# Attention over 16 wavelengths: the row-maximum broadcast one wavelength later, and 1536 instead of 1408 VectorE columns in the heads that carry FFN work

## The chip, the cores and the metric

The kernel runs on 1 core of one Trainium2 chip. The metric is the device time of one execution in microseconds (us), lower is better. Before the change it is 6897.66 us, the median of 3 runs (6896.25 to 6899.0).

## The reference

One transformer layer over x of 4 x 1024 x 128, float32. Attention has 16 heads of 8 columns. Every head is computed at 16 "wavelengths": the same scores, multiplied by another factor, go through a softmax of their own, and the 16 outputs are added with weights.

```
def wl_step(acc, wl):                       # 16 times
    cpm, iw = wl
    m = cpm[None, :, None, None]
    Qw = Q * m
    Kw = K * m
    scores = jnp.einsum('bhqd,bhkd->bhqk', Qw, Kw) * SCALE
    scores = scores * jnp.cos(KERR * scores * scores)
    attn = jax.nn.softmax(scores, axis=-1)
    out = jnp.einsum('bhqk,bhkd->bhqd', attn, V)
    return (acc + out * iw, None)
...
x = _layernorm(x + attention(x))
x = _layernorm(x + ffn(x))     # router, top 2 of 8 experts + identity, 128 -> 512 -> 128
```

## The kernel before

**Units of work.** There are 64 heads (4 batches of 16), each with 16 waves (wavelengths, `at` or w = 0 to 15 in the code). One wave of one head is the exponential of 1024 x 1024 scores, laid out as 128 partitions x 8192 columns (8 blocks `kt` of 1024). The scores lie in `scores` and don't depend on the wave; the wave enters as the `scale` of the exponential.

**ScalarE** computes exp of a wave into one of two slots of `ring` (L608): all 8192 columns of an even wave, and of an odd wave all but the last `cols` columns. `cols` is EARLY_COLS = 1536 in heads 0 to 15 and LATE_COLS = 1408 in heads 16 to 63. It waits for `slot_free`: TensorE must have finished with the wave two before. Every second head from 17 on has one exp for the router, a Gelu over 4096 columns and two table loads between its waves 3 and 4 (L638 to L641).

**VectorE** computes the exponential of the last `cols` columns of each odd wave in six instructions. `exponents` (L863, L866, L867) makes the power of two (`vpower`) and a mantissa, `polynomials` (L872, L873, L875) makes `vprobs`. A block b of a head belongs to wave 2b+1. `blocks_of` sets the order: at odd `at` the exponents, at even `at` the polynomials of block (at+3)//2, so a block is ready about three waves before it is used. Beside that VectorE takes the row maxima of the next head (`reduce_max` L838, two tiles at each of at = 0 to 3), adds the broadcast maxima to a row of the next head's q (`set_row` L842), copies the next head's shifted scores out of PSUM (`copy_scores` L848, two tiles at each of at = 6 to 9), copies the sums of a group of waves from `pv` (`copy_numer` L888, at = 2, 5, 8, 11, 13, 15), and normalises (L895, L897, L900).

**TensorE** multiplies each wave with the values (`weigh_values`: L711 for ScalarE's columns, L718 and L726 for VectorE's). Behind the wave it does the work of the same `at`: `transpose_numer` (L736, needs the copy of VectorE), `max_tile` (L660), `broadcast_rowmax` (L668, eight small matmuls that need all eight row maxima), `shifted_tile` (L679, needs `set_row`, and for later tiles the copy of the tile two before, since `sc` in PSUM has two buffers). All engines run their own program in order; only semaphores tie them.

**FFN.** From head 16 on, a pair of heads carries one tile of 128 tokens through projection, norm, router and FFN of an earlier batch. The first head of a pair ("part 1", even heads) has the projection, the norm, the router and the first FFN matmuls (`tile_slice` L768, `copy_hidden` L933, at = 12 to 15); the second ("part 2", odd heads) has the Gelu and the second FFN matmuls. In part 1 VectorE's first tile step at at = 5 (L914, L915) waits for a transpose of TensorE (L745).

Of the kernel before, what the change touches and what calls it, by code (L numbers as in the profile page):

```python
# [76 lines left out]
WAVES = tuple(range(1, W, 2))  # L77
BLOCKS = len(WAVES)
VBUFS = 2
EARLY_COLS, LATE_COLS = 1536, 1408  # L80
VCOLS = max(EARLY_COLS, LATE_COLS)
VTILES = 2
assert VCOLS <= VTILES * S - HALF
# [9 lines left out]
def build(nc, x, wq, bq, wk, bk, wv, bv, wo, bo, pm, iw, rw, rb, w1, w2, out):  # L93
# [9 lines left out]
    with ctx:  # L103
# [543 lines left out]
        def max_tile(pe, m, t, slot_read=None):  # L647

            if t == 0:
                pe.wait_ge(qk_loaded, QK_LOADS * (m + 1))  # L650
            if t >= 2:
                pe.wait_ge(sc_free, USES * m + t - 1)
            elif t == 0 and not (isinstance(m, int) and m == 0):
                pe.wait_ge(sc_free, USES * m)
            if slot_read is not None:
                pe.wait_ge(*slot_read)
            for half in range(2):
                first = (2 * (t % 2) + half) * (P // GROUPS)
                cols = slice(half * HALF, (half + 1) * HALF)
                last = nc.tensor.matmul(slot_of(t)[:, cols], head_q[first:first + D, t * P:(t + 1) * P],  # L660
                                        head_k[first:first + D, cols], start=True, stop=True)
            last.then_inc(sc_full, 1)

        def broadcast_rowmax(pe, m):

            pe.wait_ge(sc_free, USES * m + KT)
            for t in range(KT):
                last = nc.tensor.matmul(slot_of(ROW_USE)[:, t * P:(t + 1) * P], rowmax[:, t:t + 1].to_broadcast([P, P]),  # L668
                                        ident[:, :], start=True, stop=True)
            last.then_inc(sc_full, 1)  # L670

        def shifted_tile(pe, m, k):

            use = ROW_USE + 1 + k
            pe.wait_ge(sc_free, USES * m + max(use - 1, ROW_USE + 1))
            for half in range(2):
                first = (2 * (k % 2) + half) * (P // GROUPS)
                cols = slice(half * HALF, (half + 1) * HALF)
                last = nc.tensor.matmul(slot_of(use)[:, cols], head_k[first:first + ROWS, k * P:(k + 1) * P],  # L679
                                        head_q[first:first + ROWS, cols], start=True, stop=True)  # L680
            last.then_inc(sc_full, 1)
# [48 lines left out]
        def transpose_numer(pe, n, f):  # L730
            if f % 2 == 0:
                pe.wait_ge(tr_read, NF // 2 * n + f // 2 + START)
            pe.wait_ge(pv_read, NF * n + f + 1)
            for blk in range(4):
                at = (f % 2) * 4 + blk
                last = nc.tensor.matmul(tr[:, 0, at * 2 * VC:(at + 1) * 2 * VC], numer[:, blk * P:(blk + 1) * P],  # L736
                                        fold[:, :], start=True, stop=True)
            last.then_inc(tr_full, 1)
# [3 lines left out]
        def tile_attention(pe, i):  # L742
            pe.wait_ge(tile_in, 32 * (i + 1))
            pe.wait_ge(tile_logits_made, i + START)
            nc.tensor.transpose(tr[:, 1, 0:P], tile_att[:, :], ident[:, :]).then_inc(tile_attT_ready, 1)  # L745

        def tile_projection(pe, i):
            pe.wait_ge(tile_attT_made, i + 1)
            nc.tensor.matmul(tr[:, 1, P:2 * P], tile_attT[:, :], wo_sb[:, :], start=True, stop=True).then_inc(tile_y, 1)

        def tile_transpose(pe, i):
            pe.wait_ge(tile_x1_made, i + 1 + START)
            nc.tensor.transpose(tr[:, 1, 2 * P:3 * P], tile_x1[:, :], ident[:, :]).then_inc(tile_x1T_ready, 1)
# [30 lines left out]
        def head_products(pe, n, tile_no=None, part=0, more=True, carried=True, cols=LATE_COLS):  # L784

            buf = 1 if part == 2 else 0
            for at in range(W):
                weigh_values(pe, n, buf, at, cols)  # L790
                if at == 0:
                    if carried:
                        transpose_numer(pe, n - 1, NF - 1)
                elif FILL_OF[at] != FILL_OF[at - 1]:
                    transpose_numer(pe, n, FILL_OF[at - 1])
                if more:
                    if at == 0 and tile_no is not None:
                        max_tile(pe, n + 1, 0, (tile_hidden_copied, 4 * tile_no + 3) if part == 2 else None)
                        max_tile(pe, n + 1, 1, (tile_hidden_copied, 4 * tile_no + 4) if part == 2 else (tile_added, tile_no + START))
                    elif at < 4:  # L800
                        max_tile(pe, n + 1, 2 * at)
                        max_tile(pe, n + 1, 2 * at + 1)
                    elif at == 4:
                        broadcast_rowmax(pe, n + 1)
                    elif 6 <= at < 10:
                        shifted_tile(pe, n + 1, 2 * (at - 6))
                        shifted_tile(pe, n + 1, 2 * (at - 6) + 1)
                if tile_no is not None and part == 1:
                    if at == 5:
                        tile_attention(pe, tile_no)  # L810
                    elif at == 9:
                        tile_projection(pe, tile_no)
                    elif at == 11:
                        tile_transpose(pe, tile_no)
                    elif at == 13:
                        tile_router(pe, tile_no)
                    if at >= 12:
                        tile_slice(pe, tile_no, n + 1, at - 12)
                if tile_no is not None and part == 2 and 10 <= at < 14:
                    tile_part_two(pe, tile_no, n + 1 if more else n, at - 10)  # L820
# [19 lines left out]
        def set_row(dve, m):  # L840
            dve.wait_ge(sc_full, USES * m + ROW_USE + 1)
            nc.vector.scalar_tensor_tensor(head_q[:, :], sc[:, ROW_USE % 2, :], row_sign[:, 0:1], head_q[:, :],  # L842
                                           ALU.mult, ALU.add).then_inc(sc_free, 1)
# [33 lines left out]
        def blocks_of(dve, n, at, cols, more, ahead):  # L877
            block, step = (at + 3) // 2, exponents if at % 2 else polynomials
            if block < BLOCKS:
                step(dve, n, block, cols)  # L880
            elif more:
                step(dve, n + 1, block - BLOCKS, cols if ahead is None else ahead)
# [73 lines left out]
        def vector_head(dve, n, i=None, part=0, then=None, more=True, carried=True, cols=LATE_COLS, ahead=None):  # L956

            for at in range(W):  # L960
                if at == 1 and carried:
                    normalise(dve, n - 1, NF // 2 - 1)
                if at == 3 and carried:
                    sum_wavelengths(dve, n - 1)
                if at in (6, 12):
                    normalise(dve, n, at // 6 - 1)
                if at + 1 == W or FILL_OF[at] != FILL_OF[at + 1]:
                    copy_numer(dve, n, FILL_OF[at])
                if more:
                    if at < 4:  # L970
                        reduce_max(dve, n + 1, 2 * at)
                        reduce_max(dve, n + 1, 2 * at + 1)
                    elif at == 5:
                        set_row(dve, n + 1)
                    elif 6 <= at < 10:
                        if at == 6:
                            dve.wait_ge(probs_ready, W * n + START)
                        copy_scores(dve, n + 1, 2 * (at - 6))
                        copy_scores(dve, n + 1, 2 * (at - 6) + 1)
                if at in TILE_SLOTS and part == 1:  # L980
                    tile_part_one_vector(dve, i, TILE_SLOTS.index(at), then)
                if at >= 12 and part == 1:
                    copy_hidden(dve, i, at - 12)
                if at in (12, 13) and part == 2:
                    add_experts(dve, i, at - 12, then)
                blocks_of(dve, n, at, cols, more, ahead)
                if at == 4 and part == 2:
                    tile_gates(dve, i, then)
                if at == 15 and part == 2:
                    tile_finish(dve, i, then)  # L990
# [542 lines left out]
```

## Time and profile before

| | before |
|---|---|
| median of 3 runs | 6897.66 us |
| the profiled execution | 6897.99 us |
| its span from first to last instruction | 6896.4 us |
| ScalarE busy | 6691.7 us (97%) |
| VectorE busy | 6084.2 us (88%) |
| TensorE matmul busy | 6018.8 us (87%) |
| time that the profile's page gives to ScalarE's own work on the chain that ended last | 52% |
| DMA moved | 149.98 MB, mean 22 GB/s |

The profiled execution is 0.33 us above the median. A busy share is an average over the span; which engine a wait ends on has to be read from the timeline of a head. The eight-column timeline merges instructions of one line that follow one another on one engine, with their count.

### The profile page before, as it was taken

The page shows a single profiled execution, that of the slowest core. Times are in us where ns is not written, and L with a number is a line of the kernel's source. Part 1 is how long each engine was busy: PE and PEld are TensorE (multiplying, and loading weights), DVE is VectorE, ACT ScalarE, POOL GpSimd, SP SyncE. Part 2 cuts the span into 40 slices and gives each one's busy share as a digit, 9 for nine tenths or more (in the row PEclk, how much of TensorE's full clock was granted, in tenths as well). Part 3 has the DMA queues.
Part 4 walks back from the last instruction along what each step waited for, and adds up shares of the span by engine and source line. Part 5 has one row for each costly group of instructions (what it writes and reads, how often), then busy time and mean ns, then how long its engine had stood idle before and what let it go on. Part 6 is the DMA issues. An engine that isn't in the chain of part 4 may idle for free.

```text
span 6896.4 us, 124337 instructions
## 1 busy us (share of the span) xinstructions
PE 6018.8 (87%) x48836; PEld 2412.3 (35%) x48836; DVE 6084.2 (88%) x6972; ACT 6691.7 (97%) x1209; POOL 178.7 (3%) x244
## 2 busy tenths in 40 slices
PE   7888888888888888888888898988888888988888
PEld 3222222222333333333333333333333333333336
DVE  7889989988999889999889999899988899998883
ACT  6999999999999999999999999999999999999993
POOL 0000000000000000000000000000000000000000
PEclk8999999999999999999999999999999999999999
DMA  2000000000101001010010010110110100100100
GB/s 61 3 5 4 4 4 5 5 3 5 30 26 30 18 29 30 16 30 22 28 30 24 22 31 18 29 30 16 30 30 20 30 24 22 30 18 29 30 16 35
DMA packets 60392, 149.98 MB, mean 22 GB/s; under 512 B 11168, under 2 KB 27424, under 8 KB 59680
## 3 DMA queue, kind: packets, MB, share of 16 engines
q1 hardware_dynamic: 52960, 136.89, 6.5%
q0 software_dynamic: 2816, 3.68, 0.8%
q8 instruction: 437, 7.16, 0.4%
q10 hardware_dynamic: 4160, 2.10, 0.1%
q14 instruction: 19, 0.16, 0.0%
HBM read 132.14 MB, written 10.49 MB: 21 GB/s over the span
## 4 chain that ended last, share of the span: by engine, by line
ACT 52%; PE 19%; issue 15%; DVE 8%; ACTq 5%; DVEq 0%; SPq 0%; DMA 0%
ACT ring L608 51%; PE pv L711 13%; ACTq L605 4%; DVE rowmax L838 3%; DVE ring L873 1%; DVE vprobs L872 1%; ACT tile_h L640 1%; PE sc L668 1%; PE tr L1322 1%; PE sc L1312 1%; PE pv L726 1%; PE sc L660 1%; PE sc L679 1%; ACTq L606 1%; PE tr L736 0%
## 5 line engine op out<-in xcount | busy, mean ns | idle before, releaser
L608 ACT ACTIVATE ring<-scores 128x6784 f32<-128x6784 f32 (+2 forms) x1023 | 6477.1, 6427 | 35.2 <-PE pv L726 21.8
L711 PE MATMUL pv<-ring,vh 128*32 128x512 f32 (+1 forms) x30464 | 3919.0, 614 | 746.8 <-ACT ring L608 740.3
L711 PEld LDWEIGHTS pv<-ring,vh 128*32 128x32 f32 x30464 | 989.9, 113 | 3185.0 <-issue 1877.9
L718 PE MATMUL pv<-vpower,vlast 128*32 128x512 f32 (+1 forms) x3072 | 881.9, 566 | 0.0
L875 DVE SCALAR_TENSOR_TENSOR vprobs<-ring,vprobs 128x1408 f32<-128x1408 f32 (+1 forms) x512 | 849.1, 1658 | 17.5
L872 DVE SCALAR_TENSOR_TENSOR vprobs<-ring,vprobs 128x1408 f32<-128x1408 f32 (+1 forms) x512 | 845.4, 1651 | 8.0
L873 DVE SCALAR_TENSOR_TENSOR ring<-ring 128x1408 f32<-128x1408 f32 (+1 forms) x512 | 845.0, 1650 | 0.0
L838 DVE TENSOR_REDUCE rowmax<-sc 128x1 f32<-128x1024 f32 x512 | 599.8, 1212 | 184.6 <-PE sc L660 184.6
L848 DVE COPY scores<-sc 128x1024 f32<-128x1024 f32 (+1 forms) x512 | 600.6, 1214 | 8.1 <-PE sc L679 7.4
L726 PE MATMUL pv<-vprobs,vlast 128*32 128x512 f32 (+1 forms) x3072 | 531.2, 566 | 0.0
L863 DVE TENSOR_SCALAR vprobs<-scores,scales_log 128x1408 int32<-128x1408 f32 (+2 forms) x512 | 491.9, 961 | 7.6 <-DVE tile_z L915 5.4
L866 DVE TENSOR_SCALAR ring<-vprobs 128x1408 int32<-128x1408 int32 (+1 forms) x512 | 470.2, 918 | 17.6
L736 PEld LDWEIGHTS tr<-fold,numer 128*128 128x128 f32 x3072 | 371.7, 191 | 323.2 <-issue 321.5
L867 DVE TENSOR_SCALAR vpower<-vprobs 128x1408 int32<-128x1408 int32 (+1 forms) x512 | 462.2, 903 | 0.0
L736 PE MATMUL tr<-fold,numer 128*128 128x64 f32 x3072 | 424.3, 281 | 0.8 <-DVE numer L888 0.8
L888 DVE COPY numer<-pv 128x512 f32<-128x512 f32 x384 | 263.2, 685 | 169.5 <-PE pv L726 165.1
L660 PE MATMUL sc<-kt_,qt 8*128 8x512 f32 x2048 | 340.7, 645 | 9.7 <-DVE rowmax L838 9.4
L679 PE MATMUL sc<-qt,kt_ 9*128 9x512 f32 x2048 | 304.2, 645 | 3.1 <-DVE scores L848 1.7
L718 PEld LDWEIGHTS pv<-vpower,vlast 128*32 128x32 f32 x3072 | 277.8, 110 | 3.2
L726 PEld LDWEIGHTS pv<-vprobs,vlast 128*32 128x32 f32 x3072 | 129.3, 110 | 306.4 <-issue 306.4
L895 DVE RECIPROCAL recip<-tr 128x48 f32<-128x48 f32 (+1 forms) x192 | 80.7, 420 | 159.6 <-PE tr L736 159.5
L668 PE MATMUL sc<-ident,rowmax 128*128 128x128 f32 x1024 | 138.9, 292 | 77.3 <-DVE rowmax L838 77.3
(163 smaller groups left out, 2626.3 us busy)
## 6 DMA issues: line engine op xcount, KB each, us to landing
tile_w<-in_L_ffn_w SPq DMA_DIRECT2D x192, 512.0 KB, 3.9
qt<-q_scratch SPq DMA_DIRECT2D x256, 36.0 KB
kt_<-k_scratch SPq DMA_DIRECT2D x256, 36.0 KB
ring<-in_L_ffn_w SPq DMA_DIRECT2D x2, 2048.0 KB, 10.6
ring<-in_L_attn_x ACTq DMA_DIRECT2D x4, 512.0 KB, 6.9
q_scratch<-ring SPq DMA_DIRECT2D x4, 512.0 KB, 4.0
k_scratch<-ring SPq DMA_DIRECT2D x4, 512.0 KB, 4.9
v_scratch<-ring SPq DMA_DIRECT2D x4, 512.0 KB, 4.8
```

Of the source, the lines that this page charges most:

```text
L608: nc.scalar.activation(ring[:, i % SLOTS, 0:cols], scores[:, bass.ds(n % 2, 1), :, :].rearrange("p o k s -> p (o k s)")[:, 0:cols], ACT.Ex ...
L711: last = nc.tensor.matmul(sums(g, begin, min(end, edge)), vh[:, buf, kt, window], ring[:, w % SLOTS, begin:min(end, edge)], start=(first a ...
L718: nc.tensor.matmul(sums(g, begin, end), vlast[:, buf, kt - KT + VTILES, 0, window], vpower[:, at, begin - edge:end - edge], start=False, s ...
L726: last = nc.tensor.matmul(sums(2 * qh + kt % 2, begin, end), vlast[:, buf, kt - KT + VTILES, 1, window], vprobs[:, at, begin - edge:end - ...
L736: last = nc.tensor.matmul(tr[:, 0, at * 2 * VC:(at + 1) * 2 * VC], numer[:, blk * P:(blk + 1) * P], fold[:, :], start=True, stop=True)
L838: nc.vector.tensor_reduce(rowmax[:, t:t + 1], sc[:, t % 2, :], axis=AX.X, op=ALU.max).then_inc(sc_free, 1)
L848: nc.vector.tensor_copy(scores[:, bass.ds(m % 2, 1), k, :].rearrange("p o s -> p (o s)"), sc[:, use % 2, :]).then_inc(sc_free, 1)
L863: nc.vector.tensor_scalar(bits, score, scales_log2[:, bass.ds(WAVES[block] * H + m % H, 1)], BITS_AT_ZERO, ALU.mult, ALU.add).then_inc(vex ...
L866: nc.vector.tensor_scalar(mant.bitcast(I32), bits, MANTISSA, ONE, ALU.bitwise_and, ALU.bitwise_or).then_inc(vexp_step, 1)
L872: nc.vector.scalar_tensor_tensor(probs, mant, EXP2_GAMMA, probs, ALU.add, ALU.mult).then_inc(vexp_step, 1)
L873: nc.vector.scalar_tensor_tensor(mant, mant, EXP2_ALPHA, mant, ALU.add, ALU.mult).then_inc(vexp_step, 1)
L875: nc.vector.scalar_tensor_tensor(probs, mant, EXP2_BETA, probs, ALU.add, ALU.mult).then_inc(vexp_step, 1)
```

## The change

Two things. `LATE_COLS` becomes 1536, so in heads 16 to 63 ScalarE leaves 1536 instead of 1408 columns of each odd wave to VectorE. The boundary then falls on a multiple of 512, so TensorE's split of one 512-column matmul in two (128 + 384) disappears there. And, in all heads, TensorE issues `broadcast_rowmax` behind wave 5 instead of behind wave 4, while VectorE runs `set_row` at at = 5 behind its `exponents` instead of ahead of them (and, in part 1 heads, also behind the tile step).

```
-EARLY_COLS, LATE_COLS = 1536, 1408
+EARLY_COLS, LATE_COLS = 1536, 1536
...
                     elif at < 4:
                         max_tile(pe, n + 1, 2 * at)
                         max_tile(pe, n + 1, 2 * at + 1)
-                    elif at == 4:
+                    elif at == 5:
                         broadcast_rowmax(pe, n + 1)
...
-                    elif at == 5:
-                        set_row(dve, n + 1)
...
                 blocks_of(dve, n, at, cols, more, ahead)
+                if more and at == 5:
+                    set_row(dve, n + 1)
```

TensorE in a part 1 head with FFN, waves 4 to 6, before: the broadcast (L668) stands ahead of wave 5, and the wave has a 128-column and a 384-column piece.

```order
L711 MATMUL pv<-ring,vh 32x512 x16
L666 REGISTER_ALU
L668 MATMUL sc<-ident,rowmax 128x128 x8
L703 REGISTER_ALU
L711 MATMUL pv<-ring,vh 32x512 x11
L711 MATMUL pv<-ring,vh 32x128
L715 ISA
L718 MATMUL pv<-vpower,vlast 32x384
```

The same place after: wave 5 comes first, then the broadcast, then the transpose of the tile (L745), then wave 6.

```order
L711 MATMUL pv<-ring,vh 32x512 x11
L715 ISA
L718 MATMUL pv<-vpower,vlast 32x512
...
L726 MATMUL pv<-vprobs,vlast 32x512 x3
L666 REGISTER_ALU
L668 MATMUL sc<-ident,rowmax 128x128 x8
L743 REGISTER_ALU
L745 MATMUL tr<-ident,tile_att 128x128
L703 REGISTER_ALU
L711 MATMUL pv<-ring,vh 32x512 x16
```

The broadcast has moved behind wave 5 and stands between it and the tile's transpose, for which VectorE waits.

VectorE at at = 5 of a part 1 head, before: `set_row` (L842) stands right behind `copy_numer` (L888).

```order
L888 COPY numer<-pv 128x512
L841 REGISTER_ALU
L842 SCALAR_TENSOR_TENSOR qt<-sc,row_sign,qt 128x1024
L912 ISA
L914 COPY tile_attT<-tr 128x128
L915 TENSOR_TENSOR tile_z<-tile_x,bo_sb 128x128
L405 ISA
L863 ISA
L863 TENSOR_SCALAR vprobs<-scores,scales_log 128x1408
L865 ISA
L866 TENSOR_SCALAR ring<-vprobs 128x1408
L867 TENSOR_SCALAR vpower<-vprobs 128x1408
```

After:

```order
L888 COPY numer<-pv 128x512
L912 ISA
L914 COPY tile_attT<-tr 128x128
L915 TENSOR_TENSOR tile_z<-tile_x,bo_sb 128x128
L405 ISA
L863 ISA
L863 TENSOR_SCALAR vprobs<-scores,scales_log 128x1536
L865 ISA
L866 TENSOR_SCALAR ring<-vprobs 128x1536
L867 TENSOR_SCALAR vpower<-vprobs 128x1536
L841 REGISTER_ALU
L842 SCALAR_TENSOR_TENSOR qt<-sc,row_sign,qt 128x1024
```

`set_row` is now the last of the group; the three instructions of `exponents` and the tile step run ahead of it.

## Rows read from the trace of the kernel before

**Rows 1.** Page, part 1: engine, busy us (share of the span), instructions.

```profile
PE 6018.8 (87%) x48836; PEld 2412.3 (35%) x48836; DVE 6084.2 (88%) x6972; ACT 6691.7 (97%) x1209; POOL 178.7 (3%) x244
```

**Rows 2.** Groups by line and form, ScalarE: busy us, mean ns | idle before, releaser.

```profile
L608 ACT ACTIVATE ring<-scores 128x8192 f32<-128x8192 f32 x391 | 2748.6, 7030 | 11.9 <-PE pv L711 11.5
L608 ACT ACTIVATE ring<-scores 128x6784 f32<-128x6784 f32 x384 | 2248.2, 5855 | 3.6 <-PE pv L726 2.2
...
L608 ACT ACTIVATE ring<-scores 128x6656 f32 x120 | 689.2, 5744 | 18.7 <-PE pv L726 18.7
```

**Rows 3.** Groups by line and form, VectorE's polynomials and exponents at 1408 and 1536.

```profile
L875 DVE SCALAR_TENSOR_TENSOR vprobs<-ring,vprobs 128x1408 f32<-128x1408 f32 x384 | 624.1, 1625 | 13.1
...
L863 DVE TENSOR_SCALAR vprobs<-scores,scales_log 128x1408 int32<-128x1408 f32 x384 | 362.5, 944 | 7.4 <-DVE tile_z L915 5.4 <-PE pv L726 1.2
...
L875 DVE SCALAR_TENSOR_TENSOR vprobs<-ring,vprobs 128x1536 f32<-128x1536 f32 x128 | 225.0, 1758 | 4.4
...
L863 DVE TENSOR_SCALAR vprobs<-scores,scales_log 128x1536 int32 x112 | 113.2, 1011 | 0.0
```

**Rows 4.** Timeline of TensorE, head 9 (no FFN): start, us, instruction, count [idle before].

```profile
1032.37 2.05 PE L668 MATMUL sc<-ident,rowmax 128*128 128x128 f32 x16 [2.93 <-DVE rowmax L838]
```

**Rows 5.** Timeline of ScalarE, the same head, waves 7 and 8.

```profile
1038.97 12.68 ACT L608 ACTIVATE ring<-scores 128x6656 f32 x2 [1.48 <-PE pv L726]
```

**Rows 6.** Timeline of VectorE, the same head, at = 3 to 6.

```profile
1029.97 2.34 DVE L838 TENSOR_REDUCE rowmax<-sc 128x1 f32<-128x1024 f32 x2
...
1040.27 0.68 DVE L888 COPY numer<-pv 128x512 f32<-128x512 f32 x1
...
1042.07 1.01 DVE L863 TENSOR_SCALAR vprobs<-scores,scales_log 128x1536 int32 x1
...
1044.86 0.45 DVE L895 RECIPROCAL recip<-tr 128x48 f32<-128x48 f32 x1
```

**Rows 7.** Timeline of VectorE, head 32 (part 1): at = 0, 5, 6, 11.

```profile
3399.92 2.35 DVE L838 TENSOR_REDUCE rowmax<-sc 128x1 f32<-128x1024 f32 x2 [1.81 <-PE sc L660]
...
3431.26 0.68 DVE L888 COPY numer<-pv 128x512 f32<-128x512 f32 x1
...
3436.88 0.46 DVE L895 RECIPROCAL recip<-tr 128x48 f32<-128x48 f32 x1 [0.43 <-PE tr L736]
...
3470.65 0.68 DVE L888 COPY numer<-pv 128x512 f32<-128x512 f32 x1
```

**Rows 8.** Timeline of TensorE, head 32, behind waves 6 and 12, and wave 15.

```profile
3436.77 1.14 PE L679 MATMUL sc<-qt,kt_ 9*128 9x512 f32 x8
3437.91 2.35 PE L711 MATMUL pv<-ring,vh 128*32 128x512 f32 x21
...
3473.75 1.10 PE L736 MATMUL tr<-fold,numer 128*128 128x64 f32 x8
...
3489.71 2.35 PE L711 MATMUL pv<-ring,vh 128*32 128x512 f32 x21
```

**Rows 9.** Timeline of ScalarE, head 32, waves 8 and 15.

```profile
3437.76 7.02 ACT L608 ACTIVATE ring<-scores 128x8192 f32<-128x8192 f32 x1
...
3482.72 5.84 ACT L608 ACTIVATE ring<-scores 128x6784 f32<-128x6784 f32 x1
```

**Rows 10.** Timeline of VectorE, head 34 (part 1), at = 0.

```profile
3611.95 2.35 DVE L838 TENSOR_REDUCE rowmax<-sc 128x1 f32<-128x1024 f32 x2 [3.50 <-PE sc L660]
```

**Rows 11.** Timeline of TensorE, wave 0 of head 34, wave 4 of heads 33 and 35.

```profile
3604.48 5.34 PE L711 MATMUL pv<-ring,vh 128*32 128x512 f32 x32 [2.42 <-ACT ring L608]
...
3527.32 6.54 PE L711 MATMUL pv<-ring,vh 128*32 128x512 f32 x32 [6.76 <-ACT ring L608]
...
3737.93 5.35 PE L711 MATMUL pv<-ring,vh 128*32 128x512 f32 x32 [6.77 <-ACT ring L608]
```

**Rows 12.** Windows: us, busy (count) of PE, PEld, DVE, ACT, POOL, granted clock, DMA, GB/s.

```profile
3527.00:3534.00 7.00, 6.67 (x33) 1.60 (x34) 6.83 (x9) 6.02 (x2) 0.00 (x0) 0.56 0.01 2
...
3437.00:3442.00 5.00, 5.00 (x48) 1.60 (x44) 4.93 (x6) 5.00 (x2) 0.00 (x0) 1.00 0.02 3
```

## The prediction

> **What bounds the kernel now.** I read the busy shares first: ScalarE is busy 97% of the span [rows 1]. Next, ScalarE's exponentials by form: in 1023 instructions its idle time ahead of them is 11.9 + 3.6 + 18.7 us and a little more [rows 2]. So the time is ScalarE's work, plus the few places where a wait reaches it, plus start and tail, which the change doesn't touch. The 18.7 us fall on the odd waves of the heads without FFN, all "<-PE L726": TensorE was late with a wave. The timeline says why. In head 9 TensorE is idle for 2.93 us, waiting for the last row maximum, before the broadcast of 2.05 us [rows 4]; only then comes wave 5, and ScalarE, which needs wave 5 to be done, stands 1.48 us at wave 7 [rows 5]. Broadcast end to ScalarE's release (1034.42 to 1038.97) also says that a wave of 1536 columns costs TensorE 4.5 us. The 120 instructions are 15 heads, and 18.7 / 1.48 = 12.6, so 12 or 13 of them look like this.
>
> VectorE is the engine to fear. In head 32 it waits 1.81 us at at = 0 [rows 7], then works without a gap to speak of to at = 11; only 0.43 us at at = 6 stand between. Its lateness, not its 88% average, decides what the larger blocks cost.
>
> **The change part by part.**
>
> ScalarE's smaller share. 384 instructions of 6784 columns at 5855 ns become 6656 columns at 5744 ns [rows 2]: 384 x 0.111 = 43 us less. ScalarE is what bounds, so all of it counts: -43.
>
> Broadcast behind wave 5. TensorE no longer waits for the row maximum ahead of wave 5, and the 2.05 us of the broadcast go behind it, where TensorE has room: wave 5 is done about 4.55 us after ScalarE hands it over, and ScalarE's wave 6 takes 7.02, so 2.4 us are free for 2.05. The waits of odd waves, 18.7 + 3.6 = 22.3 us [rows 2], vanish: -22. The 11.9 us ahead of even waves are another thing: the Gelu stands between waves 3 and 4 of part 2 heads, TensorE idles 6.8 us, and its wave 4 then takes 6.54 us in head 33, 5.35 us in head 35 [rows 11]. In the first case the granted clock is 0.56 of 2.4 GHz, mostly the 1.2 GHz level, against 1.00 in a stretch without such idle time [rows 12]. This stays. Which of the two cases a pair gets will shift with its length, between 0 and 24 pairs at about 1 us: 0 to 24 us against 12 now. I take 14: +2.
>
> VectorE's larger blocks. A polynomial instruction goes from 1625 to 1758 ns, an exponent instruction from 944 to 1011 [rows 3]: 3 x 0.133 = 0.4 us per even `at`, 3 x 0.067 = 0.2 per odd one, 4.8 us per head, 230 us over 48 heads. None of it lies on ScalarE's path as such. Its cover is VectorE's waiting, 6896 - 6084 = 812 us in all [rows 1]. But from at = 0 to 11 of a part 1 head it is 0.43 us [rows 7], so lateness builds up inside the head.
>
> TensorE's two pieces (128 and 384) become one 512. That is at most some 0.1 us off an odd wave, on an engine that waits; I count nothing.
>
> `set_row` behind the exponents. This adds the new wait. TensorE needs `set_row` for its first shifted tile, behind wave 6; behind that tile are queued the second one, wave 7 and all else. `set_row` now ends where the whole group of at = 5 ended before. On SyncE the loads of the next head wait for the last shifted tile, which moves by 2 us at most of the 100 it has; GpSimd waits for whole heads. Both: 0.
>
> - Heads without FFN. In head 9 that end is 1044.86 [rows 6], before it was 1042.07. TensorE would do the two tiles by 1044.9 + 1.14 = 1046.05, and wave 7 by 1050.55. ScalarE, without its stall, ends wave 8 at 1038.97 + 12.68 - 1.48 = 1050.17: it would stand 0.4 us in place of 1.48. Where VectorE's chain starts 1.7 us earlier, a spread that heads 32 and 34 show (below), there is no stall. Lower end 0, upper end the old 1.48 in each of 15. I take 0.5 each: +7.
> - Part 1 heads, wave 7. In head 32 the group ran from 3431.26 to 3436.45 (the reciprocal's start less its wait) [rows 7]. VectorE is 3 x 0.4 + 2 x 0.2 = 1.6 us later there, and 0.2 for the group itself: `set_row` ends at 3438.25. The tiles take to 3439.4 (1.14 us [rows 8]), wave 7 to 3443.9. ScalarE ends wave 8 at 3437.76 + 7.02 [rows 9] less 4 x 0.11 = 3444.3. It just fits. In head 34 the chain starts 3.50 - 1.81 = 1.69 us later (VectorE arrived alike and waited longer [rows 7, 10]): 1.25 us of stall.
> - Part 1 heads, waves 12 to 15. `copy_numer` at at = 11 was at 3470.65 and TensorE needed it at 3473.75, behind wave 12 [rows 7, 8]. VectorE is later by 1.8 - 0.43 + 3 x 0.4 + 2 x 0.2 = 3.0 us: the copy ends at 3474.3, so TensorE goes on 0.55 us later. From there to wave 15 it is back to back, and ScalarE is 0.9 us earlier. ScalarE needs wave 15 when its next wave ends, 3482.72 + 5.84 + 6.93 (7.02, less 0.1 of overlap with the one before), and had it at 3489.71 + 4.5, so 1.3 us were to spare [rows 8, 9]: 1.3 - 0.55 - 0.9 = -0.2. So 0.2 us of stall, and with the later start 1.25 + some 0.4.
>
> Between 0.2 and 1.7 us per pair, about 0.95 in the mean; 24 pairs: +23. Behind an idle TensorE some waves will run at the lower clock, +1. Both ends: 0, if VectorE has room that I don't see, and 3 us a pair, if the lower clock falls on wave 7 too (next part).
>
> A rule weighed. Rows 11 and 12 show wave 4 at 5.35 or 6.54 us behind 6.8 us of idle time, and wave 0 at 5.34 behind 2.42. The Trainium skill, TensorE: Matmul & The Clock Gate, section "Why this matters for your kernels", says that gaps without matmuls between bursts bring the half clock back. By that rule the trace agrees, and the wait for `set_row`, 1.9 to 3.4 us that TensorE now idles ahead of wave 7, could cost more than it lasts.
>
> Sum, from the profiled execution: 6898 - 43 - 22 + 2 + 7 + 23 + 1 = 6866. It stood 0.3 us above the median, so the same number holds for that.
>
> **The rivals.**
>
> A. No new wait. VectorE's lateness is absorbed, ScalarE only loses its waits: 6898 - 65 = 6833 at the lowest, up to 6850. For it: head 32 fits at wave 7. Against it: in head 34 nothing is left to absorb, and the misfit is over 1 us.
>
> B. The new wait and the clock, slower than before. TensorE idles ahead of wave 7 for `set_row`, its clock falls to 1.2 GHz, wave 7 takes 1.7 us more (an estimate: by that much the slow wave 0 of head 34 put off VectorE's start against head 32 [rows 7, 10, 11]), and the waves 12 to 15 add theirs. Early heads: 1.5 us, 22 in all; part 1 heads 3.7 us, 89 in all: 6898 - 65 + 2 + 22 + 89 = 6946. Milder forms fill the stretch from 6880. It turns to slower than before from (6898 - 6833 - 2 - 7) / 24 = 2.3 us a pair, and to measurably slower from 2.9. For it: rows 11. Against it: in head 9 TensorE idled 2.93 us ahead of the broadcast [rows 4] and wave 5 still took 4.5 us.
>
> C. The broadcast's wait only moves. TensorE waits for `set_row` as long as it did for the row maximum, in early heads too: 22 in place of 7, and the rest as forecast: 6881.
>
> **How the numbers follow.** Forecast 0.52 (6850 to 6880), A 0.20, B 0.18 (two thirds of it within 0.2% of before or below), C 0.10. The range 6840 to 6893 leaves out the lower half of A and the upper two thirds of B. Faster by over 0.2% (below 6884) is the forecast, A, C and a little of B: 0.78. Within 0.2%, about what a measurement of this kernel can tell from no change: 0.14. Slower: 0.08.
>
> **What the profile of the changed kernel would show.** ScalarE: no form of 6784 columns, 504 of 6656 at 5.74 us, busy time near 6649 us. TensorE: no idle time ahead of L668 for L838 to speak of; new idle time ahead of L679 with L842 as releaser, in early heads under 3 us, in part 1 heads 2 to 3.5 us. ScalarE's idle time ahead of odd waves: near 0.5 us a head without FFN at wave 9 (not 7), near 1 us in part 1 heads, at wave 9 and around waves 15 and 0. VectorE busy near 6084 + 230 = 6314 us. The prediction is wrong if ScalarE's idle sum is far from 18 + 7 + 23 us, or if wave 7 of many heads takes over 4.5 us (B), or if L842 releases nobody (A).

## The result and the profile after

The changed kernel takes 6932.53 us (median of 6 runs, 6921.02 to 6936.2) against 6897.26 before (6 runs): ratio 1.0049, 95% interval 1.0039 to 1.006. It is slower by 0.5%, where the prediction had 6866 and a range of 6840 to 6893. The profiled execution has a span of 6929.3 us, 32.9 more than before.

The page of the changed kernel, part 1 and two of the costliest groups, stands beside [rows 1]: ScalarE works 38 us less, VectorE 223 us more.

```profile
PE 6133.2 (89%) x48068; PEld 2294.6 (33%) x48068; DVE 6306.8 (91%) x6972; ACT 6654.1 (96%) x1209; POOL 192.3 (3%) x244
...
L608 ACT ACTIVATE ring<-scores 128x6656 f32<-128x6656 f32 (+1 forms) x1023 | 6439.6, 6382 | 104.0 <-PE pv L726 95.4
...
L679 PE MATMUL sc<-qt,kt_ 9*128 9x512 f32 x2048 | 324.1, 676 | 95.3 <-DVE qt L842 93.6
```

ScalarE's groups by line and form in the changed kernel (busy us, mean ns | idle before) answer to [rows 2]:

```profile
L608 ACT ACTIVATE ring<-scores 128x8192 f32<-128x8192 f32 x391 | 2746.1, 7023 | 8.6 <-PE pv L711 6.7
L608 ACT ACTIVATE ring<-scores 128x6656 f32<-128x6656 f32 x392 | 2251.2, 5743 | 82.8 <-PE pv L726 82.8
...
L608 ACT ACTIVATE ring<-scores 128x6656 f32 x120 | 689.1, 5743 | 12.6 <-PE pv L726 12.6
```

The saving in ScalarE's work is there: the odd waves take 5743 ns in place of 5855. What came on top is waiting. ScalarE's idle time ahead of its exponentials was 11.9 + 3.6 + 18.7 + 0.9 = 35 us (the 0.9 stand in a fourth form, the eight odd waves of head 0) and is 104. 104 - 35 - 38 = +31 of the 32.9. The odd waves of the later heads carry it, 82.8 us in place of 3.6; the x392 holds head 0 too, with 1.5 of the 82.8. In the heads 1 to 15 (x120) 18.7 became 12.6.

By head and wave: 73.9 us stand at wave 9 of 23 of the 24 part 1 heads. Twelve of them (18, 22, 26 and so on) wait about 4.1 us each, the eleven between them (20, 24, 28 and so on) about 2.25.

Who makes ScalarE wait? TensorE, which in turn waits for `set_row` (L842), as the waits of the changed kernel say (total us, times, longest us). Before, L842 held TensorE up for 1.4 us in all.

```profile
PEld sc L679 <- DVE qt L842: 98.8, 37, 3.6
ACT ring L608 <- PE pv L726: 95.4, 42, 4.1
PE sc L679 <- DVE qt L842: 93.6, 37, 3.5
```

Now one part 1 head of the changed kernel, head 34, at waves 6 to 8. TensorE's timeline (some rows of the 128 x 512 pieces are left out; a matmul stands as two records, so the 16 of L711 that open a wave are x32):

```profile
3648.22 3.64 PE L711 MATMUL pv<-ring,vh 128*32 128x512 f32 x32 [0.34 <-ACT ring L608]
3651.79 1.10 PE L736 MATMUL tr<-fold,numer 128*128 128x64 f32 x8
3656.39 2.09 PE L679 MATMUL sc<-qt,kt_ 9*128 9x512 f32 x8 [3.49 <-DVE qt L842]
3658.41 4.14 PE L711 MATMUL pv<-ring,vh 128*32 128x512 f32 x19
...
3663.67 1.03 PE L726 MATMUL pv<-vprobs,vlast 128*32 128x512 f32 x6
3664.63 1.14 PE L679 MATMUL sc<-qt,kt_ 9*128 9x512 f32 x8
```

VectorE's timeline at the same place, the group of at = 5:

```profile
3650.94 0.68 DVE L888 COPY numer<-pv 128x512 f32<-128x512 f32 x1
...
3652.26 1.02 DVE L863 TENSOR_SCALAR vprobs<-scores,scales_log 128x1536 int32<-128x1536 f32 x1 [0.24 <-DVE tile_z L915]
...
3655.06 1.28 DVE L842 SCALAR_TENSOR_TENSOR qt<-sc,row_sign,qt 128x1024 f32<-128x1024 f32 x1
```

ScalarE's timeline, waves 9 and 10, and the windows (us, busy of PE, PEld, DVE, ACT, POOL, granted clock, DMA, GB/s) ahead of and behind TensorE's wait:

```profile
3664.83 12.70 ACT L608 ACTIVATE ring<-scores 128x6656 f32<-128x6656 f32 x2 [4.11 <-PE pv L726]
```

```profile
3648.00:3652.00 4.00, 3.78 (x34) 1.15 (x34) 3.97 (x5) 4.00 (x2) 0.00 (x0) 1.00 0.00 0
3656.00:3665.00 9.00, 8.61 (x50) 2.29 (x54) 8.21 (x9) 4.89 (x2) 0.00 (x0) 0.66 0.01 2
```

TensorE is ready for its first shifted tile at 3652.9 and gets `set_row` at 3656.3. That is the wait that the prediction priced. But behind it the granted clock is 0.66 in the mean, mostly the 1.2 GHz level. The two tiles take 2.09 us, not the 1.14 of [rows 8]; wave 7 lasts from 3658.41 to 3664.7, 6.3 us in place of 4.5. Together that is 2.7 us more, and the 1.25 us of the forecast became 4.11 us of ScalarE's waiting.

Head 32, for which the prediction has no stall at wave 9, is one of the eleven others. TensorE idles 2.69 us, the tiles run at their old 1.14 us, but wave 7 (3446.16 to 3452.35) takes 6.2 us, and the granted clock there is 0.79:

```profile
3445.09 1.14 PE L679 MATMUL sc<-qt,kt_ 9*128 9x512 f32 x8 [2.69 <-DVE qt L842]
3446.16 3.67 PE L711 MATMUL pv<-ring,vh 128*32 128x512 f32 x19
...
3451.32 1.03 PE L726 MATMUL pv<-vprobs,vlast 128*32 128x512 f32 x6
```

```profile
3452.49 12.68 ACT L608 ACTIVATE ring<-scores 128x6656 f32<-128x6656 f32 x2 [2.25 <-PE pv L726]
```

```profile
3444.00:3452.00 8.00, 6.91 (x46) 1.83 (x46) 7.93 (x8) 6.23 (x1) 0.00 (x0) 0.79 0.01 2
```

### The profile page after: what moved, and what is told of

It is laid out like the page before. It is cut to its first block, busy times and chain, and to the rows that moved or that the text cites. A ratio compares the mean times of both kernels' runs of the same rounds, so it can differ in the third digit from the quotient of the medians.

```text
span 6929.3 us, 122801 instructions
## 1 busy us (share of the span) xinstructions
PE 6133.2 (89%) x48068; PEld 2294.6 (33%) x48068; DVE 6306.8 (91%) x6972; ACT 6654.1 (96%) x1209; POOL 192.3 (3%) x244
## 4 chain that ended last, share of the span: by engine, by line
ACT 47%; PE 18%; issue 17%; DVE 12%; ACTq 5%; DVEq 1%; DMA 0%; SPq 0%
ACT ring L608 45%; PE pv L711 12%; ACTq L605 4%; DVE rowmax L838 3%; DVE ring L873 2%; DVE vprobs L872 2%; PE sc L679 1%; DVE vprobs L863 1%; DVE vpower L867 1%; ACT tile_h L640 1%; PE pv L726 1%; PE sc L1312 1%; PE tr L1322 1%; PE tr L736 1%; PE sc L660 1%
## 5 line engine op out<-in xcount | busy, mean ns | idle before, releaser
L608 ACT ACTIVATE ring<-scores 128x6656 f32<-128x6656 f32 (+1 forms) x1023 | 6439.6, 6382 | 104.0 <-PE pv L726 95.4
L711 PE MATMUL pv<-ring,vh 128*32 128x512 f32 x29696 | 3994.1, 634 | 625.5 <-ACT ring L608 621.7
L711 PEld LDWEIGHTS pv<-ring,vh 128*32 128x32 f32 x29696 | 997.1, 115 | 3287.2 <-issue 2215.0
L718 PE MATMUL pv<-vpower,vlast 128*32 128x512 f32 x3072 | 1004.5, 608 | 0.0
L875 DVE SCALAR_TENSOR_TENSOR vprobs<-ring,vprobs 128x1536 f32<-128x1536 f32 x512 | 900.2, 1758 | 17.6
L872 DVE SCALAR_TENSOR_TENSOR vprobs<-ring,vprobs 128x1536 f32<-128x1536 f32 x512 | 896.5, 1751 | 8.0
L873 DVE SCALAR_TENSOR_TENSOR ring<-ring 128x1536 f32<-128x1536 f32 x512 | 896.2, 1750 | 0.0
L726 PE MATMUL pv<-vprobs,vlast 128*32 128x512 f32 x3072 | 529.1, 592 | 0.0
L863 DVE TENSOR_SCALAR vprobs<-scores,scales_log 128x1536 int32<-128x1536 f32 (+1 forms) x512 | 517.2, 1010 | 10.1 <-DVE tile_z L915 5.4
L866 DVE TENSOR_SCALAR ring<-vprobs 128x1536 int32<-128x1536 int32 x512 | 495.6, 968 | 17.7
L867 DVE TENSOR_SCALAR vpower<-vprobs 128x1536 int32<-128x1536 int32 x512 | 487.8, 953 | 0.0
L736 PEld LDWEIGHTS tr<-fold,numer 128*128 128x128 f32 x3072 | 371.6, 191 | 323.2 <-issue 288.0
L736 PE MATMUL tr<-fold,numer 128*128 128x64 f32 x3072 | 424.3, 281 | 0.8 <-DVE numer L888 0.8
L888 DVE COPY numer<-pv 128x512 f32<-128x512 f32 x384 | 262.7, 684 | 73.3 <-PE pv L726 64.5
L780 PE MATMUL sc<-tile_w,tile_h 128*128 128x128 f32 x1536 | 195.8, 281 | 4.9 <-DVE scores L848 4.9
```

What stands on the lines that cost most here:

```text
L608: nc.scalar.activation(ring[:, i % SLOTS, 0:cols], scores[:, bass.ds(n % 2, 1), :, :].rearrange("p o k s -> p (o k s)")[:, 0:cols], ACT.Ex ...
L711: last = nc.tensor.matmul(sums(g, begin, min(end, edge)), vh[:, buf, kt, window], ring[:, w % SLOTS, begin:min(end, edge)], start=(first a ...
L718: nc.tensor.matmul(sums(g, begin, end), vlast[:, buf, kt - KT + VTILES, 0, window], vpower[:, at, begin - edge:end - edge], start=False, s ...
L726: last = nc.tensor.matmul(sums(2 * qh + kt % 2, begin, end), vlast[:, buf, kt - KT + VTILES, 1, window], vprobs[:, at, begin - edge:end - ...
L863: nc.vector.tensor_scalar(bits, score, scales_log2[:, bass.ds(WAVES[block] * H + m % H, 1)], BITS_AT_ZERO, ALU.mult, ALU.add).then_inc(vex ...
L867: nc.vector.tensor_scalar(vpower[:, at, 0:cols].bitcast(I32), bits, EXPONENT, None, ALU.bitwise_and).then_inc(vexp_step, 1)
```

## The experiments

Theory W: the loss comes from `set_row` standing behind the exponents. TensorE idles for it ahead of the first shifted tile, and behind that idle time its clock is low, which costs more than the wait. Rival V: VectorE's larger blocks make it too late for ScalarE, wherever `set_row` stands. The measured times are medians; ratios are against the kernel before, run on the same chip, where its median was 6896.3 to 6897.3 us, so differences between experiments are good to about 1 us.

**1. The columns alone.** The kernel before, with

```
-EARLY_COLS, LATE_COLS = 1536, 1408
+EARLY_COLS, LATE_COLS = 1536, 1536
```

> The kernel before with 1536 columns in all heads, broadcast and set_row where they were. Theory W (the loss comes from set_row standing behind the exponents: TensorE idles ahead of its first shifted tile, and its clock falls there): the 74 us of ScalarE's waits at wave 9 of part 1 heads are gone, the 19 us at wave 7 of heads without FFN come back, the broadcast waits about 1 us longer in part 1 heads; 43 us of ScalarE's work are saved. 6898 - 43 + 10 to 35 = 6865 to 6890. Rival V (VectorE's larger blocks alone make it too late for ScalarE, wherever set_row stands): a part 1 head still loses 3 us or more, 6925 to 6940.

Measured 6878.68 us, ratio 0.9973 (0.9963 to 0.9984). The columns alone are a gain of 18 us, and no part 1 head waits at wave 9; V falls as the cause of the loss. They are not the full 43: ScalarE's idle time ahead of the odd waves of the later heads was 3.6 us before and is now 20.6 (22.2 less 1.6 of head 0), of which 12.5 stand at wave 7 of twelve part 1 heads, with a granted clock of 1.00 ahead of each. There the later row maximum costs by itself.

```profile
L608 ACT ACTIVATE ring<-scores 128x6656 f32<-128x6656 f32 x392 | 2251.5, 5744 | 22.2 <-PE pv L726 21.9
L608 ACT ACTIVATE ring<-scores 128x6656 f32 x120 | 689.8, 5748 | 18.8 <-PE pv L726 18.8
```

**2. The order alone.** The changed kernel with 1408 columns in heads 16 to 63.

```
-EARLY_COLS, LATE_COLS = 1536, 1536
+EARLY_COLS, LATE_COLS = 1536, 1408
```

> The changed kernel with 1408 columns again in heads 16 to 63: the move of the broadcast and of set_row alone. W: heads without FFN run as in the changed kernel (4 us faster in all than before), part 1 heads get a wait of 1 to 2 us ahead of the first shifted tile, enough to drop the clock in some of them: 6895 to 6930. V: with the old blocks no loss in part 1 heads: 6890 to 6895, and no waves of 6.2 us at w = 7.

Measured 6901.46 us, ratio 1.0002 (0.9993 to 1.0011). The order alone changes nothing measurable. So neither part loses by itself: -18 and, within the noise, +4, but +35 together. The order leaves ScalarE 20.5 us of waits in the later heads, nearly all at wave 9 of nine part 1 heads, and the larger blocks make 82.8 of them. The 20.5 come from the longest of this kernel's eleven runs, 6910.33 us; they go from 6893 to 6910.

```profile
L608 ACT ACTIVATE ring<-scores 128x6784 f32<-128x6784 f32 x384 | 2247.8, 5854 | 20.5 <-PE pv L726 20.5
```

**3. `set_row` first again.** The changed kernel, with the broadcast behind wave 5 as it is, but

```
+                    elif at == 5:
+                        set_row(dve, n + 1)
...
                 blocks_of(dve, n, at, cols, more, ahead)
-                if more and at == 5:
-                    set_row(dve, n + 1)
```

> The changed kernel (1536 columns, broadcast behind wave 5) with set_row ahead of the exponents again. W: no idle time of TensorE ahead of L679 for L842, no stall at wave 9, no stall at wave 7: 43 us of ScalarE's work and about 19 us of its waits are saved, 6898 - 62 + 5 to 25 for VectorE's lateness at waves 12 to 15 = 6841 to 6861. V: still 3 us a pair, 6925 or more. A third possibility: VectorE now waits for the broadcast at set_row, and the wait shows there in heads without FFN.

Measured 6864.17 us, ratio 0.995 (0.9937 to 0.9964). Moving this one instruction back is worth 68 us. The waits at the odd waves of heads without FFN are nearly gone, and VectorE waits for the broadcast as little as in the changed kernel (3.9 us, once). The time is slightly above the expected band. ScalarE's waits ahead of the odd waves of the later heads are 24.4 us, 21 of them at waves 11 and 15 of part 1 heads and at wave 1 of the next; even waves have 15.9 where the kernel before had 11.9. VectorE's lateness shows in TensorE's waiting for `copy_numer` (L888) ahead of L736, 25.8 us against 0.8 in the changed kernel:

```profile
L608 ACT ACTIVATE ring<-scores 128x6656 f32<-128x6656 f32 x392 | 2251.2, 5743 | 24.4 <-PE pv L726 24.4
L608 ACT ACTIVATE ring<-scores 128x6656 f32 x120 | 689.2, 5743 | 0.9 <-PE pv L726 0.9
```

**4. The wait kept, the idle time filled.** Is it the wait or the clock? The changed kernel with ten matmuls whose result nobody reads, ahead of the first shifted tile of part 1 heads. (They write to `tr`, so they wait until VectorE has copied the tile's transpose out of it.)

```
                     elif 6 <= at < 10:
+                        if at == 6 and part == 1 and tile_no is not None:
+                            filler(pe, tile_no)
                         shifted_tile(pe, n + 1, 2 * (at - 6))
...
+        def filler(pe, i):
+            pe.wait_ge(tile_attT_made, i + 1)
+            for _ in range(10):
+                nc.tensor.matmul(tr[:, 1, 400:HALF], ident[:, :], ident[:, 0:HALF - 400], start=True, stop=True)
```

> The changed kernel with ten more matmuls of 112 columns (their result is used by nobody) ahead of the first shifted tile in part 1 heads, where TensorE idles for set_row: some 2.6 us of work in a stretch of 2.7 to 3.5 us of idle time. The wait for set_row itself stays. If the fallen clock carries most of the loss: shifted tiles and wave 7 run at 1.14 and 4.5 us again in place of 2.0 and 6.2, the stall per part 1 head falls from 3.5 us to about 1, and the time to 6932 - 24 x 2.4 = about 6875 (6865 to 6895). If the wait alone carries it: 6930 or a little more.

Measured 6851.75 us, ratio 0.9932 (0.9917 to 0.9948): 81 us less than the changed kernel, for 24 x 2.4 us more of TensorE work, and below the expected band. The same place in head 34 of this kernel (the ten matmuls are L750, x20 in records, and `set_row` is L849), and the window behind the wait:

```profile
3618.84 2.44 PE L750 MATMUL tr<-ident 128*128 128x112 f32 x20
3622.51 1.14 PE L679 MATMUL sc<-qt,kt_ 9*128 9x512 f32 x8 [1.23 <-DVE qt L849]
3623.58 2.35 PE L711 MATMUL pv<-ring,vh 128*32 128x512 f32 x19
...
3628.01 1.14 PE L679 MATMUL sc<-qt,kt_ 9*128 9x512 f32 x8
```

```profile
3622.00:3630.00 8.00, 7.49 (x66) 2.13 (x70) 7.90 (x9) 6.64 (x2) 0.00 (x0) 1.00 0.01 2
```

```profile
3628.21 12.68 ACT L608 ACTIVATE ring<-scores 128x6656 f32<-128x6656 f32 x2 [1.36 <-PE pv L726]
```

TensorE still can't start the tiles before `set_row`: 2.44 + 1.23 us go by. But the granted clock is 1.00, tiles and wave 7 take 1.14 and 4.5 us again, and ScalarE waits 1.36 us, not 4.11. The forecast of 1.25 us for this head was right for a TensorE at full clock. In head 32 what is left is 0.56 us. The time fell below the band because the band allowed about 1 us of waiting in every part 1 head: at wave 9 eight of the 24 wait, 7.6 us in all, against 73.9 in the changed kernel. Another part these ten matmuls don't explain: in the 16 heads without FFN, whose instructions are the same in both kernels, ScalarE's waits ahead of odd waves fell from 14.1 to 4.2 us (see the last section).

**5. Half of it.** Five matmuls in place of ten.

```
-            for _ in range(10):
+            for _ in range(5):
```

> The changed kernel with five extra matmuls (half of e4_filler's ten) ahead of the first shifted tile in part 1 heads: some 1.3 us of work in 2.7 to 3.5 us of idle time. If the clock decides and idle time must be nearly gone for it to stay up, the slow wave 7 stays in most part 1 heads and the time lies near 6930; if the loss shrinks in step with the idle time, near 6890; if any matmul in the stretch is enough, near 6852 as with ten. Theory W with the clock allows all three and rules out only a time above 6935.

Measured 6917.24 us, ratio 1.0031 (1.0019 to 1.0043). Much nearer to none than to ten: with 1.54 us of idle time left ahead of the tiles, the tiles keep their 1.14 us, but wave 7 is slow again, at a granted clock of 0.79.

```profile
3638.75 1.32 PE L750 MATMUL tr<-ident 128*128 128x112 f32 x10
3641.61 1.14 PE L679 MATMUL sc<-qt,kt_ 9*128 9x512 f32 x8 [1.54 <-DVE qt L849]
3642.69 3.72 PE L711 MATMUL pv<-ring,vh 128*32 128x512 f32 x19
```

```profile
3641.00:3649.00 8.00, 7.38 (x50) 2.03 (x54) 7.90 (x9) 5.74 (x1) 0.00 (x0) 0.79 0.01 2
```

**6. The same ten matmuls elsewhere.** A control: behind wave 8 of part 1 heads.

```
+                if tile_no is not None and part == 1 and at == 8:
+                    filler(10)
```

> The changed kernel with the same ten extra matmuls in part 1 heads as e4_filler, but behind wave 8 in place of ahead of the first shifted tile. A control: if e4_filler gains because its matmuls stand in the idle stretch ahead of the shifted tiles and keep the clock up for wave 7, nothing is gained here and 2.6 us of TensorE work come on top of a late TensorE: 6932 or more, up to 6990. If extra matmuls anywhere in the head did it: near 6852.

Measured 6928.81 us, ratio 1.0048 (1.0031 to 1.0065), as the changed kernel. TensorE still idles 2.69 us for `set_row` in each of 23 part 1 heads, and ScalarE's waits ahead of the later heads' odd waves are 71 us (the 72.8 of their form less 1.6 of head 0). It is the place that counts, not the matmuls.

**7. The two gains apart.** Broadcast behind wave 5, `set_row` first, 1408 columns: experiments 2 and 3 together.

> Broadcast behind wave 5, set_row ahead of the exponents, 1408 columns in heads 16 to 63. It parts the two gains: the order alone should save the 19 us of waits of heads without FFN and the 3 us of part 1 heads, and with VectorE's smaller blocks there is no lateness at waves 9 to 15: 6897 - 22 = 6875 (6868 to 6882). Against e3_row_first (6864) it tells what the 43 us of ScalarE's work are worth once VectorE pays for them: about 11 us. If VectorE's lateness costs nothing, the difference is 43 and this run takes 6907.

Measured 6873.09 us, ratio 0.9967 (0.9955 to 0.998). The order of the broadcast is worth 23 us against the kernel before on the same chip if `set_row` stays first; ScalarE has no waits at all ahead of odd waves. VectorE now waits 35.1 us for the broadcast at `set_row`, which does not reach ScalarE. The columns add 9 to that, not 43.

**8. All idle stretches filled.** As experiment 4, and

```
+                if tile_no is None:
+                    filler({10: 6, 11: 8, 12: 3, 13: 8, 14: 3, 15: 8}.get(at, 0))
+                elif part == 2:
+                    filler({3: 22, 14: 2, 15: 8}.get(at, 0))
```

> As e4_filler, and extra matmuls also in the other stretches in which TensorE idles: behind waves 10 to 15 of heads without FFN, behind waves 3 (the Gelu, 22 of them), 14 and 15 of part 2 heads. If what is left of the loss in e4_filler (6852) comes from waves at the lower clock (wave 0 of part 1 heads, which puts off VectorE's chain by 1.7 us, and wave 4 behind the Gelu), the slow waves vanish and 10 to 20 us more are saved: 6832 to 6842. If extra matmuls in those stretches only get in the way of real ones: 6852 or more.

Measured 6838.77 us, ratio 0.9916 (0.9901 to 0.9931), with experiment 9 the fastest of all. ScalarE's waits on odd waves are 12.2 + 0.5 us:

```profile
L608 ACT ACTIVATE ring<-scores 128x6656 f32<-128x6656 f32 x392 | 2252.1, 5745 | 12.2 <-PE pv L726 10.7
...
L608 ACT ACTIVATE ring<-scores 128x6656 f32 x120 | 691.3, 5761 | 0.5 <-PE pv L726 0.5
```

**9. The same with `set_row` first**, and without the matmuls ahead of the shifted tiles.

> set_row ahead of the exponents (as e3_row_first, 6864) with the extra matmuls of e7_warm except those ahead of the first shifted tile, where no wait is left. With VectorE's chain starting 1.7 us earlier in part 1 heads, its lateness at waves 9 to 15 (about 23 us of ScalarE's waits in e3_row_first) should fall by more than half and the waits behind the Gelu vanish: 6830 to 6845.

Measured 6841.24 us, ratio 0.9921 (0.9906 to 0.9936). With the clock held up (0.98 in the mean of the span in both, 0.95 in the changed kernel), the place of `set_row` no longer matters; without, it was 68 us.

**10. The changed order and filled stretches, 1408 columns.**

> The kernel of e7_warm (changed order, extra matmuls in all idle stretches) with 1408 columns in heads 16 to 63. With the pair e2_order_alone (6901) and the changed kernel (6932) it makes a square: without the extra matmuls the wider blocks cost 31 us. If they only cost through the clock, they gain here what ScalarE saves, up to 43 us: 6870 to 6882 against 6839. If VectorE's lateness costs by itself: the same 6839 to 6850.

Measured 6880.75 us, ratio 0.9976 (0.9966 to 0.9985). The same step from 1408 to 1536 columns costs 31 us without the extra matmuls (6901.46 to 6932.53) and gains 42 with them (6880.75 to 6838.77). Not all of the 42 is ScalarE's smaller share: its exponentials keep it busy 35 us less (6475.2 to 6440.1), and it waits 7 us less ahead of them (20.6 to 13.6). Of the 20.6, 16.1 stand at wave 9 of thirteen part 1 heads at a granted clock of 1.00, and there the extra matmuls are in the way themselves: with the smaller blocks `set_row` ends before they do. In head 34 it (L853 here) ends at 3631.08, and they (L749) end at 3633.26:

```profile
3629.80 1.28 DVE L853 SCALAR_TENSOR_TENSOR qt<-sc,row_sign,qt 128x1024 f32<-128x1024 f32 x1
```

```profile
3630.82 2.44 PE L749 MATMUL tr<-ident 128*128 128x112 f32 x20
```

Without these waits the step would gain about 42 - 16 = 26 us, an estimate. That the sign of the step turns with the clock stands either way.

**11. The kernel before with filled stretches** (those of experiment 9).

> The kernel before with the extra matmuls of e8_warm_row_first (behind waves 10 to 15 of heads without FFN, behind waves 3, 14 and 15 of part 2 heads). It tells what the lower clock already cost before the change. If slow waves 0 are what put ScalarE's 1.48 us ahead of wave 7 of 13 heads without FFN, and slow waves 4 what put it 1 us at wave 6 of every second part 2 head, both go: 6897 - 19 - 11 - 3 = 6864 (6862 to 6872). If the row maximum itself comes too late, whatever the clock: the 19 us stay, 6883.

Measured 6880.12 us, ratio 0.9976 (0.9966 to 0.9985): 17 us of the 33 expected, and nearer to 6883, the time for a row maximum that is too late whatever the clock. The waits behind the Gelu went (11.9 to 1.0 us on even waves), but those at wave 7 of heads without FFN stayed, 14.0 us. In head 9 TensorE idles 2.06 us for the row maximum, and now the broadcast itself is slow, 3.35 us in place of the 2.05 of [rows 4]:

```profile
1028.59 3.35 PE L668 MATMUL sc<-ident,rowmax 128*128 128x128 f32 x16 [2.06 <-DVE rowmax L846]
```

**12. The same with 1536 columns.**

> The kernel of e9_before_warm (old order, extra matmuls behind waves 10 to 15 of heads without FFN and waves 3, 14, 15 of part 2 heads; 6880 us) with 1536 columns in all heads. It completes the square for the old order: e1_columns_alone less before was -18 us without the extra matmuls. If the clock is what eats the columns' gain there too, it is -35 to -43 here: 6838 to 6846. If VectorE's later row maxima (about 1 us later at the broadcast ahead of wave 5) eat it, it is -18 again: 6862.

Measured 6872.9 us, ratio 0.9965 (0.9952 to 0.9977), 11 us above the higher of the two expected values. In the old order the columns gain 18 us without the extra matmuls and 7 with them. The larger blocks make the row maxima later: TensorE's idle time ahead of the broadcast grows from 52.1 us (experiment 11) to 90.5, and the waits that reach ScalarE are

```profile
L608 ACT ACTIVATE ring<-scores 128x6656 f32<-128x6656 f32 x392 | 2252.0, 5745 | 24.5 <-PE pv L726 24.5
L608 ACT ACTIVATE ring<-scores 128x6656 f32 x120 | 690.0, 5750 | 18.2 <-PE pv L726 18.2
```

The extra matmuls stood in other stretches, not ahead of the broadcast. How much of this is the late maximum and how much the clock behind it is not shown by an experiment; at wave 7 of part 1 heads the trace has twelve waits of 0.3 us with a granted clock of 1.00 in the 12 us ahead of them, and ten of 1.4 us with 0.86.

Medians in us by order and by the columns of heads 16 to 63 ("filled": extra matmuls in TensorE's idle stretches, ahead of the shifted tiles only in the second line):

| order | 1408 | 1536 | 1408, filled | 1536, filled |
|---|---|---|---|---|
| broadcast behind wave 4, `set_row` first | 6897 (before) | 6878.7 | 6880.1 | 6872.9 |
| broadcast behind wave 5, `set_row` last | 6901.5 | 6932.5 (changed) | 6880.8 | 6838.8 |
| broadcast behind wave 5, `set_row` first | 6873.1 | 6864.2 | | 6841.2 |

Three more stand outside the table: ten matmuls at the right place 6851.8, five 6917.2, ten at another place 6928.8.

## Why the prediction was wrong

**ScalarE's smaller share, -43 us.** Right in the instructions (5855 to 5743 ns; 512 odd waves have 6656 columns, not 504). That "all of it counts" no pair of runs shows: without extra matmuls the columns gain 18 us in the old order (experiment 1) and 9 in the new one (experiments 7 and 3), and the 42 between experiments 10 and 8 hold 7 of waits.

**The broadcast behind wave 5, -22 us.** Right: with `set_row` left where it was, the order gained 23 us (experiment 7). In the changed kernel TensorE's idle time ahead of L668 is 1.3 us, against 77.3 before.

**VectorE's larger blocks, 230 us more.** 223 measured. Lateness inside the part 1 head built up as worked out: TensorE waited 3.49 us for `set_row` in head 34 and 2.69 in head 32, where the prediction has 3.4 and 1.9.

**`set_row` behind the exponents, heads without FFN, +7 us.** 12.6 us were measured on the odd waves of heads 1 to 15, and 1.5 in head 0. Near the number, but not by 0.5 us in each: 11.5 us are three waits at wave 9 of heads 1, 3 and 5, and most heads have none. The cause is that of the next step. In head 3 TensorE idles 2.77 us for `set_row`, the tiles take 2.09 us, the granted clock is 0.65, and ScalarE waits 3.81 us:

```profile
436.76 2.09 PE L679 MATMUL sc<-qt,kt_ 9*128 9x512 f32 x8 [2.77 <-DVE qt L842]
```

```profile
437.00:446.00 9.00, 9.00 (x54) 2.13 (x54) 8.04 (x8) 5.19 (x2) 0.00 (x0) 0.65 0.01 2
```

**`set_row` behind the exponents, part 1 heads: the step that failed.** The prediction took 0.95 us a pair, 23 us, for the wait, and +1 for "some waves will run at the lower clock". The odd waves of the later heads have 81 us of waits (82.8 less 1.5 of head 0), 3.4 a pair, 73.9 of them at wave 9 of part 1 heads. Of the two terms the wait was sized about rightly: when the clock is held up, 1.36 us are left in head 34, where the working has 1.25, and 0.56 in head 32, where it has none. The clock's term was mis-sized: tiles and wave 7 take 2.7 us longer in head 34 and 1.7 in head 32. Over the twelve and the eleven heads that is 12 x 2.7 + 11 x 1.7 = 51 us, an estimate, against the +1 of the sum. Holding the clock up at this one place (experiment 4) took ScalarE's waits at wave 9 from 73.9 to 7.6 us; the control (experiment 6) left 71 us ahead of the later heads' odd waves. That is rival B, "TensorE idles ahead of wave 7 for `set_row`, its clock falls", with its 3.7 us a pair for part 1 heads and 1.7 us for wave 7; it had a chance of 0.18. Its 22 us for the heads without FFN were too many (14). The argument that set it aside was one row: in head 9 TensorE had idled 2.93 us ahead of the broadcast without a slow wave 5. One head says little, as the heads of one kernel differ (in the changed kernel heads 1, 3 and 5 met the low clock, heads 2 and 4 did not), and the prediction itself had three rows of the other kind in view [rows 11]. A second effect was left out: the tiles ahead of wave 7 run slowly as well in twelve of the heads, 2.09 us in place of 1.14. The sum also has 0.2 to 0.4 us a pair for waves 12 to 15, of which the changed kernel shows 0.6 us in all, and nothing for wave 5 of part 1 heads, where 6.9 us were measured.

The rule of the Trainium skill that the prediction weighed (TensorE: Matmul & The Clock Gate, "Why this matters for your kernels") pointed the right way: by that rule idle gaps between bursts bring the half clock back, and the trace agrees, at 0.66 in the mean behind 3.49 us of idle time and 1.00 when 2.44 us of that were filled.

**Behind the Gelu, +2 us.** 8.6 us on even waves in place of 11.9; a wash.

**Rivals A and C.** A (no new wait) fell: L842 held TensorE up for 94 us. C (the same wait, only moved) fell too: the loss grows with VectorE's lateness, and in heads without FFN the waits shrank.

## What to carry to other kernels

In this kernel a wait that was put on TensorE cost what was left of its length (0.6 to 1.4 us) plus what the 5.6 us of work behind it took longer at the lower clock (1.7 to 2.7 us). The second term was the larger, so price both, and don't set the clock aside on one row. When work moves to an engine that is late already, move what others wait for ahead of it, not behind it: one instruction of 1.3 us, put behind 3 us of work, was worth 68 us. And two changes, of which one gained and one did nothing alone, lost together, so time them apart.

## What had not been expected of the hardware

Matmuls that nobody reads made the changed kernel faster by 81 us (ten in each of 24 heads) and 94 us (in all idle stretches), 1.2% and 1.4%. Against the kernel before, the second is 0.8% faster.

The same instructions did not meet the same clock in every run. Heads 0 to 15 have the same instructions in the changed kernel and in experiments 4, 5 and 6, which differ only in later heads; yet ScalarE waits ahead of the odd waves of heads 1 to 15 for 12.6, 1.1, 8.6 and 8.5 us in the four profiled executions (in head 0 for 1.5, 3.1, 1.6 and 1.6). The changed kernel also spreads more from run to run (6921.02 to 6936.2) than the kernel before (6895.82 to 6900.04). What decides in which of them the clock is low was not tried.
